# Output rows stored at the second normalisation, and the FFN's blocks added to them in memory by accumulating transfers of GpSimd

## The diff under test

Each tile of `rows` is stored to `out` by SyncE as soon as `normed2` of that tile has been written. The six adds into `rows` (three of GpSimd, four instructions of VectorE) and the seven stores behind them are gone. In their place GpSimd issues, for each of the six blocks of `ffn_out`, one transfer from SBUF to `out` that adds to what stands there. It waits for the store of that tile to have landed and for the block.

```diff
--- before.py
+++ after.py
@@ -235,8 +235,7 @@
         spread_done = sem("spread_done")
         spread_ready = sem("spread_ready")
         ffn_out_ready = sem("ffn_out_ready")
-        out_first = sem("out_first")
-        out_second = sem("out_second")
+        rows_stored = [sem(f"rows_stored{m}") for m in range(NT)]
         stored = sem("stored")
 
         layer_rows = (mask, classes, picked[0], picked[1])
@@ -268,6 +267,8 @@
         TURNS_BEFORE_LOAD = {16: (0, 0, 2), 20: (1, 0, 2), 25: (2, 0, 2), 29: (3, 0, 2), 31: (3, 2, 4), 33: (4, 0, 2),
                              35: (4, 2, 4)}
 
+        out_rows = out.rearrange("(m p) f -> p m f", p=P)
+
         def turns_to(j):
 
             return sum(2 if kind == "gate_up" else 4 for kind, _ in FFN_JOBS[:j + 1])
@@ -368,19 +369,12 @@
             for i in range(KT - 2, KT):
                 load(unit(WO, i))
 
-            def store(m, first, last):
-                sp.dma_start(out.rearrange("(m p) f -> p m f", p=P)[:, m, first:last], rows[:, m, first:last]) \
-                    .then_inc(stored, 16)
-
-            for b in range(NT):
-                sp.wait_ge(out_first, b + 1)
-                store(b // 2, b % 2 * HALF, (b % 2 + 1) * HALF)
-            for b in (NT, NT + 1):
-                sp.wait_ge(out_second, b - NT + 1)
-                store(b // 2, b % 2 * HALF, (b % 2 + 1) * HALF)
-            sp.wait_ge(out_second, NT)
-            store(NT - 1, HALF, HALF + HALF // 2)
-            sp.wait_ge(stored, 16 * (2 * NT + 1))
+            for m in range(NT):
+                sp.wait_ge(norm2_ready, m + 1)
+                sp.dma_start(out_rows[:, m, :], rows[:, m, :]).then_inc(rows_stored[m], 16)
+            for m in range(NT):
+                sp.wait_ge(rows_stored[m], 16)
+            sp.wait_ge(stored, 16 * 2 * NT)
 
         @block.gpsimd
         def _(pool):
@@ -506,11 +500,11 @@
             pool.wait_ge(lo_split, unit(WO, KT - 1))
             low_part(unit(WO, KT - 1))
 
-            for b in range(NT):
-                s = slice(b % 2 * HALF, (b % 2 + 1) * HALF)
+            for b in range(2 * NT):
+                m, s = b // 2, slice(b % 2 * HALF, (b % 2 + 1) * HALF)
+                pool.wait_ge(rows_stored[m], 16)
                 pool.wait_ge(ffn_out_ready, b + 1)
-                pool.tensor_tensor(rows[:, b // 2, s], rows[:, b // 2, s], ffn_out[:, b // 2, s], ALU.add) \
-                    .then_inc(out_first, 1)
+                pool.dma_start(out_rows[:, m, s], ffn_out[:, m, s], accum_op=ALU.add).then_inc(stored, 16)
 
         @block.tensor
         def _(pe):
@@ -1022,10 +1016,6 @@
                 .then_inc(hidden_rounded, 1)
             take_spread(1)
 
-            act.wait_ge(out_second, NT + 1)
-            act.dma_start(out.rearrange("(m p) f -> p m f", p=P)[:, NT - 1, HALF + HALF // 2:F],
-                          rows[:, NT - 1, HALF + HALF // 2:F]).then_inc(stored, 16)
-
         @block.vector
         def _(dve):
             steps = [0]
@@ -1431,21 +1421,12 @@
                     step(dve.tensor_scalar(hidden_i[:, :, s], hidden[:, :, s], top[:, 7:8], None, ALU.mult))
                 clip_rounded(hqT[:, :, s], hidden_i[:, :, s]).then_inc(hq_ready, 1)
 
-            def blocks_add(b, first, last):
-                s = slice(first, last)
-                dve.tensor_tensor(rows[:, b // 2, s], rows[:, b // 2, s], ffn_out[:, b // 2, s], ALU.add).then_inc(out_second, 1)
-
             for b in range(2 * NT):
                 s = slice(b % 2 * HALF, (b % 2 + 1) * HALF)
                 dve.wait_ge(down_done, b + 1)
                 dve.wait_ge(spread_ready, b % 2 + 1)
                 dve.scalar_tensor_tensor(out=ffn_out[:, b // 2, s], in0=bank[b], scalar=top[:, 5:6], in1=spread[:, s],
                                          op0=ALU.mult, op1=ALU.mult).then_inc(ffn_out_ready, 1)
-            dve.wait_ge(ffn_out_ready, 2 * NT)
-            blocks_add(NT, HALF, F)
-            blocks_add(NT + 1, 0, HALF)
-            for q in range(2):
-                blocks_add(NT + 2, HALF + q * HALF // 2, HALF + (q + 1) * HALF // 2)
 
 
 # ---- launch: one core. The host only lays data out. ----
```

## The program it belongs to

```python
x = x + gnn(layernorm(x), ...)                      # the rows
x = x + ffn(layernorm(x)[None], clip_x, clip_down, w_gate, w_up, w_down)[0]
return x
```

## Baseline

| what | us |
| --- | --- |
| time, median of 3 runs | 334.23 (334.19 to 334.29) |
| profiled execution, its own time | 334.16 |
| span in the trace of that execution | 332.4 |
| PE busy | 316.7 (95%) |
| DVE busy | 260.5 (78%) |
| POOL busy | 171.0 (51%) |

### Profiler output for the unedited kernel

The page is one execution under the profiler, slowest core; times in us unless marked ns, Lnnn a source line. Parts: engine busy times, 40 slices in busy tenths (PEclk is TensorE's granted clock), DMA queues, the critical chain, the costliest instruction groups (busy, mean ns, idle before and its releaser), DMA issues.

```text
span 332.4 us, 5191 instructions
## 1 busy us (share of the span) xinstructions
PE 316.7 (95%) x1865; PEld 293.2 (88%) x1866; DVE 260.5 (78%) x454; ACT 172.8 (52%) x284; POOL 171.0 (51%) x177
## 2 busy tenths in 40 slices
PE   4799999999999999999999999999998999999992
PEld 3699998888999999999999999999997778888760
DVE  4999999878477767848999377999988753768686
ACT  2834553243333345527333688988998753414620
POOL 5695686767776576500088546554874650200004
PEclk9999999999999999999999999999999999999997
DMA  7779535685837667799333552244325200000005
GB/s 282 274 267 343 215 127 189 158 288 107 296 105 148 257 180 208 178 260 276 127 126 128 141 172 78 54 112 110 102 75 175 65 0 2 0 0 1 2 2 189
DMA packets 28312, 48.37 MB, mean 146 GB/s; under 512 B 13712, under 2 KB 18688, under 8 KB 28288
## 3 DMA queue, kind: packets, MB, share of 16 engines
q1 hardware_dynamic: 23984, 40.92, 39.5%
q10 hardware_dynamic: 2096, 4.72, 4.5%
q0 software_dynamic: 2208, 2.42, 3.3%
HBM read 38.58 MB, written 3.96 MB: 128 GB/s over the span
## 4 chain that ended last, share of the span: by engine, by line
PE 84%; DVE 8%; ACT 5%; issue 1%; DMA 1%; DVEq 0%; ACTq 0%
PE psum L519 23%; PE psum L521 22%; PE psum L520 22%; PE psum L649 4%; PE psum L623 2%; PE psum L624 2%; ACT probs L910 2%; DVE pT_lo L1268 2%; PE psum L664 1%; PE psum L663 1%; DVE probs L1140 1%; PE psum L790 1%; PE psum L814 1%; DVE ffn_out L1442 1%; DMA rows<-x_rows 1%
## 5 line engine op out<-in xcount | busy, mean ns | idle before, releaser
L844 ACT ACTIVATE w_hi<-raw 128x1024 fp32r<-128x1024 f32 x56 | 58.7, 1055 | 22.3 <-PE psum L521 15.8
L423 POOL TENSOR_TENSOR w_lo<-raw,w_hi 128x1024 fp32r<-128x1024 f32 x20 | 50.4, 2528 | 29.3 <-ACT w_hi L844 26.3
L459 POOL DMA_INDIRECT layer<-staged x48 | 52.3, 1089 | 24.3 <-issue 10.7
L521 PE MATMUL psum<-xT_hi,w_lo 128*128 128x384 f32 x184 | 61.9, 336 | 0.0
L519 PE MATMUL psum<-xT_hi,w_hi 128*128 128x384 f32 x184 | 61.9, 336 | 0.0
L520 PE MATMUL psum<-xT_lo,w_hi 128*128 128x384 f32 x184 | 61.9, 336 | 0.0
L1046 DVE TENSOR_TENSOR w_lo<-raw,w_hi 128x1024 fp32r<-128x1024 f32 x36 | 46.0, 1279 | 11.1 <-ACT w_hi L844 10.8
L485 POOL TENSOR_SCALAR probs<-probs,row_inv 128x384 f32<-128x384 f32 x48 | 27.3, 586 | 34.1 <-DVE row_inv L1147 34.1
L521 PE MATMUL psum<-yT_hi,w_lo 128*128 128x384 f32 x128 | 43.1, 337 | 0.0
L519 PE MATMUL psum<-yT_hi,w_hi 128*128 128x384 f32 x128 | 43.0, 336 | 0.0
L520 PE MATMUL psum<-yT_lo,w_hi 128*128 128x384 f32 x128 | 43.0, 336 | 0.0
(11 more groups left out here) (186 smaller groups left out, 675.4 us busy)
## 6 DMA issues: line engine op xcount, KB each, us to landing
raw<-weights SPq DMA_DIRECT2D x56, 512.0 KB, 4.3
ffn_raw<-w_gate_up ACTq DMA_DIRECT2D x6, 512.0 KB, 4.8
layer<-picked SPq DMA_DIRECT2D x3, 576.0 KB, 6.5
rows<-x_rows SPq DMA_DIRECT2D x3, 512.0 KB, 4.1
k_hi<-k_hi SPq DMA_DIRECT2D x16, 96.0 KB, 2.2
k_lo<-k_lo SPq DMA_DIRECT2D x16, 96.0 KB, 2.2
ffn_raw<-w_down ACTq DMA_DIRECT2D x4, 352.0 KB, 5.7
out_rows<-rows SPq DMA_DIRECT2D x5, 256.0 KB, 2.0
```

What stands on the lines that cost most here:

```text
L423: pool.tensor_tensor(w_lo[:, r, :], raw[r][:], w_hi[:, r, :].bitcast(F32), ALU.subtract) \
L459: pool.indirect_dma_start(layers[g], bass.IndirectOffsetOnAxis(ap=staged[b][:, 0, g:g + 1], axis=0), staged[b][:, 1, g:g + 1], None).then_ ...
L521: return pe.matmul(out_ap, a_lo, b_hi, start=False, stop=last)
L844: act.activation(w_hi[:, r, :], raw[r][:], ACT.Copy).then_inc(hi_split, 1)
```

## Expected

The rate of the accumulating transfers was taken to bound the end: data from 324.8, 8.3 us at 190 GB/s, a microsecond to land, 334.1 against 331.9, about 2 us later. Forecast 336.0 us, range 332.8 to 338.6.

## Measured

Change in run time: +2.1%.

The changed kernel takes 341.44 us (median, 341.03 to 341.88) against 334.22 us of the kernel before: slower by 7.2 us, a ratio of 1.0214 with a 95% interval of 1.0202 to 1.0226. The profiled execution took 341.52 us; its span is 339.5 us against 332.4.

A forecast was written before the change was run, and what follows sets the result against it.

The forecast's parts named there:

- the whole effect behind 323 us: Kernel's end after 323 us: scaling until 327.1, adds until about 329.5, last store landing at 331.9.
- the early stores: Stores of `rows` ahead of the end: claimed to cost nothing, with transfer engines idle and no engine waiting.
- The adds and the stores behind them: End of the kernel: 2.3 us of VectorE's adds and a 2.4 us store leave the path, 4.7 us.
- The step that decided the direction: Last six transfers: adding also reads the old row, so estimated at 190 GB/s against about 380 for plain stores.
- The rate: Six accumulating transfers at the end: 1.57 MB at 190 GB/s, so 8.3 us.
- The late start: First accumulating transfer: first block ready at 323.8, data able to begin near 324.8, ending near 333.1.
- the end behind the last landing: After the last landing: the span ends half a microsecond behind it.
- The strongest case against: Last six transfers: adding at the plain rate, issues set the pace, landing 330.4, time 332.8 us; faster given 0.25.

## Review

### Why the prediction had the direction right and the size wrong

The changed kernel is slower by 7.2 us. The main cause is that the transfers that add in memory move only about 150 GB/s: with the addition left out of the same six transfers the time fell by 5.8 us. The second cause is that GpSimd issues them. For plain transfers that cost 3.9 us more than having SyncE issue them: the last landing was seen 1.3 us later (331.0 instead of 329.7), and GpSimd's drain (the `DRAIN` instruction at the end of its program) then ended last, so that the end came 2.7 us behind the landing instead of 0.4. The remaining 0.3 us lie outside the profiled spans or between the runs. The adds and stores taken off the end give back 2.5 us. The measured times divide the difference:

| step | time, us | change, us |
| --- | --- | --- |
| kernel before | 334.22 | |
| adds left out, rows stored early, blocks stored plainly by SyncE | 331.70 | -2.5 |
| the same six plain transfers issued by GpSimd | 335.64 | +3.9 |
| the same, adding to the rows in memory (the change) | 341.44 | +5.8 |

The two kernels in the middle overwrite the stored rows, so their output lacks the residual; they are there for their times. The kernel before took 334.22 to 334.32 us beside these runs, so a step is good to about 0.1 us.

**What was right.** The prediction put the whole effect behind 323 us, where VectorE scales the last blocks, and that is the right place: the scaling ends at 327.05 in the changed kernel and at 327.09 before, and the early stores cost nothing. The adds and the stores behind them did leave the path: with plain stores by SyncE the last landing was seen at 329.7 instead of 331.9. The step that decided the direction, that adding in memory would be slower than plain storing, was right too. With only the addition left out of the six transfers, the last landing fell from 336.8 to 331.0 and the time by 5.8 us.

**The rate was mis-sized.** The prediction took half the plain rate, 190 GB/s, from the argument that each byte written needs two read; that gave 8.3 us for the six blocks, beginning at 324.8. Measured were about 150 GB/s, 10.4 us, beginning at 325.85. With half the bytes in as many rows data passed for 6.3 us instead of 10.4, so most of the time goes with the bytes, but not all. As an estimate from these two, 8.2 us belong to the bytes, which is the forecast, and 2.2 us to the rows, which the prediction had at nothing; two points can't show that the parts simply add. Nor do they show why the part by bytes is half the plain rate: the profile shows 38.58 MB read from HBM before and after alike, so its records don't count the reading of the old rows, and the argument from two reads is neither confirmed nor refuted. The late start is GpSimd's: from the first block's readiness (323.8) to the first bytes 2.0 us passed, of which its first transfer took until 325.3 to be made. Adding, GpSimd made the six in 5.43 us, about 0.9 us each. Without the addition one took 0.54 us. The prediction also read the end of the kernel before wrongly, and by luck this took from its miss: the last store's data ended near 331.4 and not 330.9, so the landing at 331.9 was 0.5 us behind the data and not 1.0; in the changed kernel it was 0.6. Together, a start 1.0 us later, 2.1 us more of transfer and 0.4 us less behind it put the last landing at 336.8 where 334.1 was forecast.

**A term was missing: the end behind the last landing.** The prediction let the end follow the last landing by half a microsecond, as before. It followed by 2.7 us. GpSimd's drain at the end of its program ended 4.6 us behind its last instruction wherever nothing of its own was in flight: in the kernel before at 332.2, behind a last add that ended at 327.6; with plain stores by SyncE at 296.2, behind a last subtraction that ended at 291.6, far from the end. In the kernel before, the drain already ended within 0.1 us of SyncE's, so the profile showed the price, hidden by a near tie, before anything was changed. When GpSimd waited for its adding transfers first and drained then, the drain took 5.05 us with all of them landed, and the kernel 344.87 us. In the changed kernel it ended 2.5 us behind the last landing, as it did with halved blocks (2.5) and with plain transfers (2.4). In every run it ended at least 4.6 us behind GpSimd's last instruction and at least 2.4 us behind the last landing of GpSimd's own transfers. A drain of two parts, of which the second can't begin until GpSimd's own transfers have landed, would fit all of these; that is an inference, and no run shows what the drain does. That the price is due to GpSimd's lateness and to nothing in the addition is shown by the kernel before with its last store alone moved from ScalarE to GpSimd: the store landed at 332.1, hardly later than before, the drain ended 3.0 us behind that and 4.7 us behind the end of the issue, and the kernel took 337.05 us, 2.8 us more.

The two misses, 2.7 us in the landing and 2.2 us behind it, are most of the 5.4 us by which the forecast of 336.0 was too low.

**The strongest case against.** The prediction set against itself that adding might run at the plain rate, with GpSimd's issues setting the pace; the change would then take 332.8 us. Plain transfers by GpSimd took 335.64 us, still slower than before by 1.3 us. So even with an addition for free the change would have lost: its landing was seen 0.9 us earlier than before (331.0 instead of 331.9), and the end behind the landing was 2.2 us longer. The one gain came with SyncE issuing plain stores, 331.70 us, and none of the runs had another engine add.

The Trainium skill, "DMA: Bandwidth & Descriptors", section "Anatomy of one DMA — SWDGE (gpsimd) path", puts a transfer issued by GpSimd at about 2.0 us plus its bytes at 436 GB/s, which for 256 KB is an estimate of 2.6 us. The plain transfers here agree roughly (landing 2.4 to 3.1 us from issue, median 2.9); those that add, 3.8 to 9.1 us with a median of 7.2 and several in flight at once, do not.

### What to carry to other kernels

A transfer that adds in memory takes work off the compute engines and gives it to the transfer engines at less than half their plain rate (150 against over 300 GB/s from the same queue here), so it belongs where transfers have time to spare and not behind the last result. Before late work is given to GpSimd, look up in the queue instructions at the end when its drain finishes beside the others; here the drain ended at least 4.6 us behind GpSimd's last instruction in every run. Where the view of waits names an engine that was done long ago, read the drains of all engines and take the one that ended last.

### What the runs showed of the hardware that was not expected

- GpSimd's drain ended 4.6 us behind its last instruction with nothing left in flight, whether this was an add (327.6 to 332.2 in the kernel before) or a subtraction 38 us before the end (291.6 to 296.2). SyncE's drain took 13 ns, and VectorE's in the kernel before ended at 329.4 together with its last add.
- Making a transfer that adds took GpSimd about 0.9 us, a plain one of the same shape 0.54 us.
- Adding transfers of GpSimd and plain stores by SyncE were cut into as many packets (864 for 1.57 MB), and ran at 150 and 380 GB/s; plain transfers of GpSimd into 480, at over 300 GB/s.
- Adding transfers with rows of 1 KB instead of 2 KB ran at 125 instead of 150 GB/s, with the transfer engines 7 to 9 tenths busy.
- VectorE's add of two SBUF tiles seems to have waited for GpSimd's: with one early store of the kernel before given to GpSimd, its last add ended at 328.8 instead of 327.6, and VectorE's first took 1.99 us instead of 1.03; it ended 0.55 us behind GpSimd's in both. By the Trainium skill, "SBUF — State Buffer", section "Who interferes with whom", a VectorE instruction with two SBUF inputs contends with one of GpSimd that reads SBUF; the trace agrees, with 1.99 us against 0.54 us for an undisturbed one.
